# Causal attention: the mask of the edge blocks moved from a GpSimd selection on the probabilities to a bf16 matmul on the scores

### What does this kernel compute?

```python
# B, S, D, H = 4, 2048, 256, 16 (head size 16), float32
def layer_1_attention(X):                       # causal
    scores = einsum('bhqk,bhsk->bhqs', q, k) * scale
    causal = tril(ones((S, S), bool))
    scores = where(causal, scores, -inf)
    attn = softmax(scores)
    return einsum('hdv,bhsv->bsd', o_w, einsum('bhqs,bhsk->bhqk', attn, v))

x = layernorm(x + layer_1_attention(x))
x = layernorm(x + layer_2(x))     # attention without a mask, and a mixture of 8 experts
```

### What does the change do?

Two constants are loaded at the start: a bf16 identity (`ident16`), and `after16`, a 128 x 128 bf16 matrix with -1e30 where the query column is before the key row. For each pair of heads in an edge quad, two more matmuls (identity held, `after16` moving, 128 columns, one per head) are accumulated onto the scores of the triangle in PSUM; the exponential of those is then zero. That is four of them in an edge quad, 64 in a round. GpSimd's selection and the wait of the values on it are gone.

```diff
-    engine.wait_ge(k.ident_loaded, 16)
+    engine.wait_ge(k.ident_loaded, 48)
...
+        self.ident16 = self.sb("ident16", [P, P], BF16)
+        self.after16 = self.sb("after16", [P, P], BF16)
...
             sp.dma_start(k.ident[:, :], k.a["ident"]).then_inc(loaded, 16)
-            sp.wait_ge(loaded, 16)
+            sp.dma_start(k.ident16[:, :], k.a["ident16"]).then_inc(loaded, 16)
+            sp.dma_start(k.after16[:, :], k.a["after16"]).then_inc(loaded, 16)
+            sp.wait_ge(loaded, 48)
...
-            if causal:
-                @block.gpsimd
-                def _(pool):
-                    pool.sem_inc(masked, masks_to[-1])
-                    with rounds(k, mybir.EngineType.Pool, R) as r:
-                        for u, (n, pairs) in enumerate(units):
-                            if edge[n]:
-
-                                pool.wait_ge(probs_ready, at(r, NU, u + 1))
-                                pool.sem_inc(mask_due, 1)
-                                w0 = off(*quads[n])
-                                part, steps = prob[:, u % NPR, :, w0:w0 + P], [[0, 2], [1, P]]
-                                if len(pairs) == 2:
-                                    both = prob[:, u % NPR, :, :].rearrange("p e (h c) -> p e h c", h=2)
-                                    part, steps = both[:, :, :, w0 - HALF:w0 - HALF + P], [[0, 2], [0, 2], [1, P]]
-                                nc.gpsimd.affine_select(part, part, steps, ALU.is_ge, 0.0, base=0,
-                                                        channel_multiplier=-1).then_inc(masked, 1)
...
                             last = nc.tensor.matmul(ps[:, sc + e, columns(n, pairs, pair)],
                                                     kst[rows, pair, kb * P:(kb + 1) * P],
-                                                    qst[rows, pair, t * QT + w0:(t + 1) * QT], start=True, stop=True)
+                                                    qst[rows, pair, t * QT + w0:(t + 1) * QT], start=True, stop=not edge[n])
+                        if edge[n]:
+                            first = columns(n, pairs, pair).start
+                            for e in range(2):
+                                last = nc.tensor.matmul(ps[:, sc + e, first:first + P], k.ident16[:, :], k.after16[:, :],
+                                                        start=False, stop=True)
                     last.then_inc(scores_ready, 1)
...
-                    if edge[n]:
-                        pe.wait_ge(masked, at(r, masks_to[-1], masks_to[n]))
...
+        "ident16": np.eye(P).astype(bf),
+        "after16": np.where(np.arange(P)[None, :] < np.arange(P)[:, None], MASK, 0.0).astype(bf),
```

More of the change, by code:

```diff
@@ L690, in attend @@
     edge = [causal and kb >= SUB * t for t, kb in quads]
-    masks_to = [sum(len(of_quad[m]) for m in range(n + 1) if edge[m]) for n in range(NQ)]
     assert TURNS * NU % NSC == 0 and NU % NPR == 0
@@ L719, in attend @@
         warmed = sem("warmed")
-        mask_due = sem("mask_due")
         ones_set = sem("k_ones_set")
@@ L725, in attend @@
         probs_ready = sem("probs_ready")
-        masked = sem("masked")
         pv_done = sem("pv_done")
```

### Where does the old version spend its time?

How to read it: one execution, slowest core, us unless ns; L and a number is a source line. 1 busy time by engine, 2 the same in 40 slices (tenths; PEclk the granted TensorE clock), 3 DMA queues, 4 the chain that set the end, 5 groups by cost and what they waited for, 6 DMA issues and landing times. The chain is left out here.

```text
span 3905.5 us, 73502 instructions
## 1 busy us (share of the span) xinstructions
PE 3705.6 (95%) x24512; PEld 1510.6 (39%) x24512; DVE 896.6 (23%) x2342; ACT 3137.2 (80%) x3643; POOL 311.9 (8%) x532
## 2 busy tenths in 40 slices
PE   6649999999999799999979999999999999999998
PEld 5533333333333387777832222222222222222222
DVE  3230111100000288888830001100011000100001
ACT  3439999999999512212159999999999999999998
POOL 3201111111111100000000000000000000000000
PEclk8879999999999899999989999999999999999999
DMA  5663232222322122322221101111111111111110
GB/s 171 204 174 86 59 79 60 58 70 48 73 44 70 33 85 73 92 73 86 68 67 35 30 24 46 46 39 35 30 34 46 36 39 35 46 29 35 35 35 22
DMA packets 257083, 239.20 MB, mean 61 GB/s; under 512 B 156793, under 2 KB 167553, under 8 KB 256641
## 3 DMA queue, kind: packets, MB, share of 16 engines
q1 hardware_dynamic: 254464, 226.58, 22.2%
q0 software_dynamic: 2304, 8.39, 0.6%
HBM read 140.50 MB, written 94.37 MB: 60 GB/s over the span
## 5 line engine op out<-in xcount | busy, mean ns | idle before, releaser
L955 ACT ACTIVATE prob<-ps 128x1024 f32<-128x1024 f32 (+2 forms) x3200 | 2882.2, 1238 | 35.5 <-PE ps L869 35.5
L884 PE MATMUL ps<-prob,v_keys 128*17 128x512 f32 (+2 forms) x13312 | 1675.0, 575 | 2.5 <-ACT prob L955 1.5
L869 PE MATMUL ps<-q_stack,k_stack 49*128 49x512 f32 (+3 forms) x6656 | 1340.2, 462 | 47.1 <-DVE k_stack L966 40.7
L869 PEld LDWEIGHTS ps<-q_stack,k_stack 49*128 49x128 f32 x6656 | 575.6, 184 | 1584.1 <-ACT prob L955 1457.5
L1008 DVE COPY o_sb<-ps 128x512 f32<-128x512 f32 x128 | 88.6, 692 | 1848.2 <-PE ps L884 1848.2
L884 PEld LDWEIGHTS ps<-prob,v_keys 128*17 128x17 f32 x13312 | 220.7, 95 | 389.1 <-issue 310.2
L825 POOL TENSOR_SCALAR_AFFINE_SELECT prob<-prob 128x256 f32<-128x256 f32 (+1 forms) x384 | 186.5, 486 | 901.4 <-ACT prob L955 901.4
L1443 DVE SCALAR_TENSOR_TENSOR x<-ps,comb,x 128x256 f32<-128x256 f32 x464 | 223.7, 482 | 32.8 <-PE ps L90 13.1
L90 PE MATMUL ps<-we_high,x1t_high 128*128 128x512 f32 x512 | 208.6, 407 | 7.4 <-DVE x L1443 7.4
L974 DVE RECIPROCAL rs<-ps 128x16 f32<-128x16 f32 x128 | 33.0, 258 | 748.6 <-PE ps L893 748.6
L90 PE MATMUL ps<-we_low,x1t_high 128*128 128x512 f32 x512 | 202.7, 396 | 0.0
(11 more groups left out here) (121 smaller groups left out, 2024.2 us busy)
## 6 DMA issues: line engine op xcount, KB each, us to landing
q_parts<-part SPq DMA_DIRECT2D x128, 256.0 KB
k_parts<-part SPq DMA_DIRECT2D x128, 256.0 KB
k_stack<-k_parts SPq DMA_DIRECT2D x256, 128.0 KB, 3.0
q_stack<-q_parts SPq DMA_DIRECT2D x256, 128.0 KB
v_ones<-v SPq DMA_DIRECT2D x128, 136.0 KB, 4.9
v_keys<-v_ones SPq DMA_DIRECT2D x128, 136.0 KB, 3.1
k_stack<-k_parts SPq DMA_DIRECT2D x256, 64.0 KB, 2.8
q_stack<-q_parts SPq DMA_DIRECT2D x256, 64.0 KB
```

What stands on the lines that cost most here:

```text
L869: last = nc.tensor.matmul(ps[:, sc + e, columns(n, pairs, pair)], kst[rows, pair, kb * P:(kb + 1) * P], qst[rows, pair, t * QT + w0:(t + 1 ...
L884: last = nc.tensor.matmul(ps[32 * j:32 * j + VW, 6 + t % 2, w0:QT], vt[:, kb, j, :], prob[:, u % NPR, j % 2, columns(n, units[u][1], j // 2)],
L955: nc.scalar.activation(to, of, ACT.Exp, scale=SCALE).then_inc(probs_ready, 1)
```

### What were the times without the change?

| what | before |
|---|---|
| time, median of 3 | 3902.13 us (3901.76 to 3902.81) |
| profiled execution, its own time | 3907.92 us |
| its span | 3905.5 us |
| TensorE matmul (PE) busy in the span | 3705.6 us |
| ScalarE (ACT) busy in the span | 3137.2 us |
| GpSimd (POOL) busy in the span | 311.9 us |
| causal stage: first and last exponential start | 293.58 us to about 1312 us |

### Did it help?

The kernel now needs 3.0% more time.

| | before | after |
|---|---|---|
| time, median of 4 | 3901.95 us (3900.98 to 3902.81) | 4021.56 us (4017.88 to 4023.43) |
| ratio to before | | 1.0301 (95% interval 1.0288 to 1.0314) |
| profiled execution, its own time | 3907.92 us | 4017.88 us |
| its span | 3905.5 us | 4016.2 us |
| POOL busy | 311.9 us | 125.7 us |

The account below looks back on a forecast made before the run. ScalarE bounds the causal stage, TensorE close behind; 5.8 us of masks against 3.1 us of slack lengthens each round by 2.7 us, about 43 us over 16 rounds, taken as 36 us: 3938 us, range 3904 to 3985 us.

Parts of the forecast that it names:

- ScalarE sets the pace with TensorE close behind: Causal stage: of a 63.32 us round ScalarE computes 62.73 us and waits 0.59 us; TensorE needs about 60.2 us.
- about 3.1 us of TensorE's time in a round is free: Causal stage: TensorE's own work adds up to about 60.2 us of a 63.32 us round, leaving this slack.
- 1.59 us for each of the 24 full pieces: TensorE's time for a full quad where it isn't held up; 24 of them take 38.2 us of a round.
- one mask matmul costs 0.09 us, 5.8 us a round: TensorE, 64 added matmuls: 0.046 us floor each, estimated 0.09 us with weight load and ended row-group overlap.
- The forecast's way to no loss: Each added matmul costs only 0.046 us; 64 take 2.9 us, fit the 3.1 us slack, time stays 3902 us.
- The step that failed: TensorE: a mask needs the whole array and ends the row groups' overlap, included in its estimated 0.09 us.
- removing GpSimd's selection brings next to nothing by itself: Selection is off the path: scores run three units ahead, matmuls in flight cover the values' wait of 0.3 us or so.
- 7 us are given back: Edge quads may run a little tighter, so the loss is taken as 36 us instead of about 43 us.
- a round was to grow by 2.7 us: Causal stage: TensorE would need 66.0 us a round with the masks; 16 rounds make about 43 us.

### Why was the prediction wrong, though its direction was right?

The main cause of the 119.6 us: each pair of mask matmuls takes the whole 128-row array, between score matmuls that run two at a time in two row groups. That costs TensorE 9.5 us a round, 6.5 us in the masks' own slots and about 3 us in the scores, which the masks cut apart, and only 2.2 us of it were free. A round goes from 63.32 to 70.7 us, sixteen times. What shows it: with the same 64 mask matmuls a round, of the same length and in the same order, but each cut to 64 rows, in the row group of the scores it belongs to (so that only half of the keys were masked), the kernel took 3926.27 us where the changed one took 4021.56 us. That takes away 6.2 of the 7.4 us a round. How much of the cost is the change to the whole array itself, and how much is that two masks no longer run side by side, was not separated.

Point by point:

- That ScalarE sets the pace with TensorE close behind, and that the masks make TensorE the slower one: right. After the change ScalarE waits for scores or masks fourteen times in a round, where it waited once. With the exponential cut to a few columns, so that it can't hold TensorE up, a round of the changed kernel still takes 70.62 us.
- That about 3.1 us of TensorE's time in a round is free: mis-sized. With the exponential cut to a few columns, the kernel before takes 61.1 us a round, where the forecast had added up 60.2 us. The slack was 2.2 us. The forecast took 1.59 us for each of the 24 full pieces of 512 queries by 128 keys, read where two of the four score matmuls are 384 wide. Where all four are 512 wide, values and scores take 1.65 us, and a round has thirteen such steps: this is 0.8 of the missing 0.9 us.
- That one mask matmul costs 0.09 us, 5.8 us a round: near for the masks' own slots, 6.5 us. It is not 0.1 us apiece, though. With the mask for one head of each pair alone, a mask had 0.16 us, and a pair has 0.21 us: the first pays about 0.11 us for going over to the whole array, the second only its 0.05 us. The forecast's way to no loss, 0.046 us for every mask matmul, so holds for the second of a pair alone.
- The step that failed: the forecast put the end of the overlap between row groups into the 0.09 us, and counted nothing for the scores. Where masks stand between two units of scores, four score matmuls that had 0.61 us together have 0.80 us in two parts. The scores grew from 23.95 to 27.02 us a round, 3.1 us, the largest term that was left out; over 16 rounds it is 50 us.
- That removing GpSimd's selection brings next to nothing by itself: right. With the selection and its wait removed and no masks added, the ordinary round got 0.13 us shorter, and the program took 3913.86 us against 3907.53 us before.
- That 7 us are given back, as the pieces on the diagonal run tighter: no run shows it. The growth of the round over 16 rounds, 117 us, is nearly the whole loss of 119.6 us.

The sum: a round was to grow by 2.7 us, TensorE's 66.0 us less the 63.32 us of before. Adding 3.1 us of scores, 0.9 us of slack that wasn't there and 0.7 us of mask slots gives 7.4 us, and 16 x 7.4 = 118 us.

A rival, that the masks hurt because they sit on the crowded pieces on the diagonal and scores run only three units ahead, fell: with the same 64 matmuls moved behind scores of full pieces, where they do nothing, the kernel took 4021.66 us. The Trainium skill, page "TensorEngine Tiling (Array Packing)", section "Key Properties", states that a change of the tiling mode drains the engine. The trace agrees: a first whole-array mask has a slot of 0.16 us, a second behind it 0.05 us.

### What carries over to other kernels?

Where small matmuls share the array in row or column groups, a helper matmul on the whole array can cost more than its columns: price the way in, and what it does to the neighbours that it cuts apart, and try to give it the row group of its neighbours. This case shows it for row groups. The slack of an engine beside a saturated one has to be measured before work is moved to it: shrink the other engine's work in an experiment and read what a round still takes. Moving work off an engine that is on no path, as GpSimd was here, has little to give, so the place it goes to decides.

### What did the runs show of the hardware that was not expected?

- The cost of added matmuls was far from linear in their number: 32 whole-array mask matmuls a round lengthened it by 5.5 us, 64 by 7.3 us; for the whole program this was 93 us and 120 us.
- A weight load of 64 rows takes as long as one of 128 rows: 94 and 97 ns on average. The Trainium skill, page "TensorE: Matmul & The Clock Gate", section "LDWEIGHTS (loading the stationary operand)", states that the columns set this time and not the rows, and the trace agrees.
- With GpSimd's selection gone and nothing added, the causal stage became about 10 us longer (from the start of the first exponential to the end of the last), although its ordinary rounds became shorter. TensorE's stall at the loop back of its program, once in three rounds, left ScalarE idle for 2.2 to 2.4 us where it had been 1.2 us or 0.6 us. And three times TensorE's granted clock fell from the upper level of 2.4 GHz to the lower one of 1.2 GHz: the mean was 0.57 over the 8 us from 494 us and from 880 us, and 0.53 over the 7 us from 1297 us, where the kernel before had 1.00 over the whole stage. Ahead of the first two falls TensorE had been idle for 1.7 us and 1.9 us at the loop back; after a stall at 687 us that left ScalarE idle just as long the clock stayed at 1.00. What the stall depends on, and why the clock fell after one and not after another, stays open.
